# The store of the attention accumulator moves from the edge stage into the merge of the carried segments

### What does this kernel compute?

```python
attn_score = jnp.sum(aw_q_edge * k[row_idx], axis=-1)
score = attn_score * (relation_pri[etype] / SQRT_DK)
m = jax.ops.segment_max(score, col_idx, num_segments=n)
ex = jnp.exp(score - m[col_idx])
denom = jax.ops.segment_sum(ex, col_idx, num_segments=n)
alpha = ex / denom[col_idx]
agg = jax.ops.segment_sum(alpha[..., None] * msg_edge, col_idx, num_segments=n)
```

### Which lines change?

The accumulator becomes a tile that lives through both stages. `attention_edges` no longer stores it; VectorE waits for its last add. In `merge_carried` ScalarE's first instructions store it in three parts (partitions 0 to 64, 64 to 112 and 112 to 126), and GpSimd's gathers wait for all three beside the index. Nothing else differs.

```diff
--- before.py
+++ after.py
@@ -874,7 +874,7 @@
     ch.link(v.tensor_copy(packed[:], packed_f[:]))
 
 
-def attention_edges(nc, sem, psum, bank, c, dram):
+def attention_edges(nc, sem, psum, bank, c, dram, acc):
 
 
     CHUNK = 16
@@ -886,7 +886,6 @@
             return [sem(f"ae_{nm}{s}") for s in range(SLOTS)]
 
         qb = sbt("q", [P, NB, D])
-        acc = sbt("acc", [P, NB, CW])
         kv = sbt("kv", [P, SLOTS, G, 2 * D])
         chunk = sbt("chunk", [P, 2 * CHUNK, 3, G])
         index = sbt("index", [P, SLOTS, G], I32)
@@ -912,7 +911,7 @@
         multiplied, swept, edge_far = slots("multiplied"), slots("swept"), slots("edge_far")
         factors = slots("factors")
         sum_made, sum_added, sum_copied = (sem(f"ae_{n}") for n in ("sum_made", "sum_added", "sum_copied"))
-        carry_stored, acc_stored, gate = sem("ae_carry_stored"), sem("ae_acc_stored"), sem("ae_gate")
+        carry_stored, gate = sem("ae_carry_stored"), sem("ae_gate")
         t_gate = sem("ae_tensor_gate")
         chunk_in, index_ready, col_ready = (sem(f"ae_{n}") for n in ("chunk_in", "index_ready", "col_ready"))
         block = ctx.enter_context(nc.Block())
@@ -954,10 +953,6 @@
                     chunk_load(n + 1)
                 with sp.Fori(first + 1, first + CHUNK // SLOTS) as i:
                     rows(i)
-            sp.wait_ge(sum_added, GROUPS * PACK)
-            for a, b in ((0, 112), (112, BW)):
-                sp.dma_start(dram["sums"][0:NB * BW].rearrange("(b p) n -> p b n", p=BW)[a:b], acc[a:b]).then_inc(acc_stored, 16)
-            sp.wait_ge(acc_stored, 32)
 
         @block.gpsimd
         def _(g):
@@ -1059,6 +1054,7 @@
             for s in range(SLOTS):
                 turn(ITER - 1, s, s + 1 < SLOTS, True, True)
             turn(ITER, 0, False, False, True)
+            v.wait_ge(sum_added, GROUPS * PACK)
 
         @block.scalar
         def _(a):
@@ -1193,7 +1189,7 @@
 TOP = NB * BW - 1
 
 
-def merge_carried(nc, sem, psum, bank, c, dram):
+def merge_carried(nc, sem, psum, bank, c, dram, acc):
 
 
     with ExitStack() as ctx:
@@ -1222,6 +1218,7 @@
             "m_ready", "m_turned", "swept", "m_back", "dw_ready", "w_ready", "scaled", "hots_ready")
         dab_ready, ab_ready, added, kept, merged, scattered = sems(
             "dab_ready", "ab_ready", "added", "kept", "merged", "scattered")
+        acc_stored = sem("mc_acc_stored")
         CUTS = (0, 4, 8, RB)
         rows_in = [sem(f"mc_rows_in{n}") for n in range(3)]
         block = ctx.enter_context(nc.Block())
@@ -1250,6 +1247,7 @@
         def _(g):
             g.memset(zrow[:], 0.0).then_inc(zeroed, 1)
             g.wait_ge(indexed, 1)
+            g.wait_ge(acc_stored, 48)
             for b in range(RB):
                 g.indirect_dma_start(out=node[:, b, :], out_offset=None, in_=dram["sums"],
                                      in_offset=bass.IndirectOffsetOnAxis(ap=gi[:, b:b + 1].bitcast(U32), axis=0)).then_inc(node_in, 16)
@@ -1263,6 +1261,8 @@
 
         @block.scalar
         def _(a):
+            for first, end in ((0, 64), (64, 112), (112, BW)):
+                a.dma_start(dram["sums"][0:NB * BW].rearrange("(b p) n -> p b n", p=BW)[first:end], acc[first:end]).then_inc(acc_stored, 16)
             a.wait_ge(dw_ready, 1)
             a.activation(w[:], dw[:], ACT.Exp).then_inc(w_ready, 1)
             a.wait_ge(dab_ready, 2)
@@ -3155,8 +3155,9 @@
         stage(node_tables, nc, psum, bank, c, dram, args["x"], dict(
             k=gnn0["k_linears"], q=gnn0["q_linears"], v=gnn0["v_linears"], att=gnn0["relation_att"],
             msg=gnn0["relation_msg"], pri=gnn0["relation_pri"]), mix0["Wqkv"], mix0["Wout"], wmix)
-        stage(attention_edges, nc, psum, bank, c, dram)
-        stage(merge_carried, nc, psum, bank, c, dram)
+        with nc.sbuf_tensor("node_acc", [P, NB, CW], F32) as acc:
+            stage(attention_edges, nc, psum, bank, c, dram, acc)
+            stage(merge_carried, nc, psum, bank, c, dram, acc)
         stage(after_attention, nc, psum, bank, c, wmix, dict(
             a=gnn0["a_linears"], skip=gnn0["skip"], bout=mix0["bout"]), dram, x1, dinv)
         score, row_rs, row_shift = (sb(n, [P, NT]) for n in ("score", "row_rs", "row_shift"))
```

### What did one profiled run look like?

How to read it: one execution, slowest core, us unless ns; L and a number is a source line. 1 busy time by engine, 2 the same in 40 slices (tenths; PEclk the granted TensorE clock), 3 DMA queues, 4 the chain that set the end, 5 groups by cost and what they waited for, 6 DMA issues and landing times. The chain is left out here.

```text
span 7651.1 us, 115968 instructions
## 1 busy us (share of the span) xinstructions
PE 5462.3 (71%) x28511; PEld 4221.7 (55%) x28512; DVE 4672.0 (61%) x10456; ACT 3013.2 (39%) x7416; POOL 3606.8 (47%) x3759
## 2 busy tenths in 40 slices
PE   2999688888888885638565566555551675899999
PEld 1455466666666664437444444444441554788888
DVE  4555599999999996453444445454544998533333
ACT  0454377777777775122122222222220000233333
POOL 1222377777777774621577777777773000000000
PEclk8999899999999998869556665555555887799999
DMA  6455588888888887531322222333334786300000
GB/s 155 182 215 200 203 265 265 265 264 267 266 265 265 265 265 198 159 103 58 88 64 60 60 64 66 79 84 79 80 82 58 256 263 208 103 13 14 11 14 10
DMA packets 540173, 1124.68 MB, mean 147 GB/s; under 512 B 122908, under 2 KB 274499, under 8 KB 533199
## 3 DMA queue, kind: packets, MB, share of 16 engines
q0 software_dynamic: 216416, 661.79, 28.9%
q1 hardware_dynamic: 299864, 438.79, 18.0%
q10 hardware_dynamic: 23680, 21.44, 0.9%
HBM read 851.59 MB, written 277.90 MB: 148 GB/s over the span
## 5 line engine op out<-in xcount | busy, mean ns | idle before, releaser
L2189 POOL DMA_INDIRECT g_row<-y,g_index x1664 | 1614.0, 970 | 527.7 <-issue 506.5
L965 POOL DMA_INDIRECT ae_kv<-edge_table,ae_index x1664 | 1579.6, 949 | 551.4 <-issue 503.6
L2208 PE MATMUL psum<-g_row,g_hot 128*128 128x64 f32 x3328 | 669.1, 386 | 846.9 <-issue 779.2
L1183 PE MATMUL psum<-ae_kv,ae_edge_hot 128*128 128x266 f32 x3328 | 861.1, 402 | 401.9 <-DVE ae_kv L1043 280.0
L2208 PEld LDWEIGHTS psum<-g_row,g_hot 128*128 128x128 f32 x3328 | 647.4, 297 | 885.8 <-issue 803.9
L1183 PEld LDWEIGHTS psum<-ae_kv,ae_edge_hot 128*128 128x128 f32 x3328 | 602.2, 191 | 653.4 <-issue 362.7
L1152 PE MATMUL psum<-ae_q,ae_node_hot 128*128 x3328 | 780.9, 388 | 52.8 <-DMA ae_q<-queries 49.8
L1152 PEld LDWEIGHTS psum<-ae_q,ae_node_hot 128*128 128x128 f32 x3328 | 620.3, 191 | 139.3 <-issue 53.9
L3059 ACT ACTIVATE em_h<-psum,experts_affine 128x256 f32<-128x256 f32 x800 | 407.9, 560 | 626.7 <-PE psum L3020 442.2
L2387 DVE TENSOR_TENSOR g_acc<-g_acc,g_step_sums 128x64 f32 x832 | 190.0, 228 | 636.0 <-ACT g_step_sums L2285 382.5
L1102 ACT ACTIVATE ae_edge_hot<-iota,ae_col 128x128 f32<-128x128 f32 x1664 | 509.0, 388 | 72.7 <-issue 72.4
(11 more groups left out here) (587 smaller groups left out, 10222.2 us busy)
## 6 DMA issues: line engine op xcount, KB each, us to landing
ae_node_hot<-rel_rows SPq DMA_DIRECT2D x208, 512.0 KB, 5.3
edge_hots<-g_keep SPq DMA_DIRECT2D x208, 356.0 KB, 2.3
gn_hots<-edge_hots SPq DMA_DIRECT2D x208, 356.0 KB, 5.3
gn_row<-source_places SPq DMA_DIRECT2D x208, 256.0 KB, 5.5
ae_kv<-edge_table,ae_index POOLq DMA_INDIRECT x1664
g_row<-y,g_index POOLq DMA_INDIRECT x1664
pair_sums<-gn_out SPq DMA_DIRECT2D x624, 4.0 KB
x_sorted<-nt_x SPq DMA_DIRECT2D x52, 128.0 KB, 2.0
```

What stands on the lines that cost most here:

```text
L965: g.indirect_dma_start(out=kv[:, s, n, :], out_offset=None, in_=dram["table"], in_offset=bass.IndirectOffsetOnAxis(ap=index[:, s, n:n + 1] ...
L1183: ins = t.matmul(bank[4 + m % 2][:, 0:CW], ohs[:, n, :], kv[:, s, n, KC:2 * D], start=n % 2 == 0, stop=n % 2 == 1)
L2189: g.indirect_dma_start(out=row[:, m, n, :], out_offset=None, in_=table, in_offset=bass.IndirectOffsetOnAxis(ap=index[:, m, n:n + 1].bitcas ...
L2208: ins = t.matmul(bank[m][:, n // 2 * W:(n // 2 + 1) * W], hot[:, m, n, :], row[:, m, n, :], start=n % 2 == 0, stop=n % 2 == 1)
```

### How long did it take before?

| | |
|---|---|
| time, median of 3 | 7650.78 us (7647.15 to 7657.27) |
| profiled execution, its own time | 7652.63 us |
| its span in the profile | 7651.1 us |
| mean granted TensorE clock | 0.818 |
| busy share PE / DVE / ACT / POOL | 71% / 61% / 39% / 47% |
| the stretch from the accumulator's last add to the first load of `after_attention` | 3015.65 to 3107.46 us |
| DMAs of the gathered node rows, issue to landing | 2.4 to 3.3 us, median 2.5 us |

### What happened to the run time?

Run time stayed within half a per cent, up by 0.14%.

The changed kernel takes 7664.69 us against 7653.94 us (medians of 40 executions each); the ratio is 1.0014, with a 95% interval of 1.0009 to 1.0019. That is about 11 us slower; 7648 us had been forecast, between 7639 and 7658.

The account below looks back on a forecast made before the run. The prediction took the merge to be bound by the gathers, which wait for the whole store, and the chain behind them. Of some 27 us uncovered about 3 us would reach the end, giving 7648 us, between 7639 and 7658.

Parts of the forecast that it names:

- some 27 us uncovered: Merge start: beginning at about 3018.5 instead of 3045.41 puts loads, hot tables and scans under the store; about 3 us reach the end.
- the store isn't shorter: Accumulator's store: still about 28 us for 6.70 MB at about 306 GB/s, and the gathers wait for all three parts.
- Sharing with the merge's loads: DMA engines during the store: the merge's 2.6 MB of loads cost 0 to 8.7 us, so the store lands between 3046.5 and 3055.
- The way the kernel would get slower: Merge: 4-byte-key loads and store delay each other some 14 us; store lands at about 3060, rows at 3080, about 7657 us.
- The chain behind the gathers: Merge: thirteen gathers take 19 us unstretched, 22 us stretched; VectorE reads rows at about 3071 instead of 3074.11, nothing shorter behind.
- The idea of the prediction: Whole merge: the gathers still wait for the whole store, so of some 27 us uncovered only about 3 us reach the end.
- within 0.2%: Whole kernel time: 93% chance of within 0.2%, 4% of faster by over 0.2%, 3% of slower by over 0.2%.

### Why was the prediction wrong?

The prediction was that the merge's loads and scans go under the store, that GpSimd's gathers of the node rows still wait for the whole store, and that of some 27 us uncovered about 3 reach the end. The time went up by 11 us instead. The main cause is that the change also cuts the store at partition 64. With the cut of before (0 to 112 and 112 to 126) and all else as changed, the stretch from the accumulator's last add to the next stage took 92.0 us, as before (92.2), where the changed kernel took 104.4; and the kernel before with nothing but the new cut took 108.7. In times, the first came out at 1.0005 of the kernel before (0.9993 to 1.0017) and the second at 1.0016 (1.0005 to 1.0027).

- **The step that failed: "the store isn't shorter", taken as 28 us.** The length of the old two-part store was carried over to the new three-part one, which was put at no cost. The parts 0 to 64 and 64 to 112 each lie on one side of partition 64, and where almost nothing ran beside it such a part moved at 189 to 195 GB/s, a part from 0 to 112 at 296 to 304. At the old place, with nothing beside it, the new cut made the store and its barriers 45.75 us instead of 29.73. In the merge it made the way from the store's issue to the first gather 48.0 us instead of 36.8.
- The Trainium skill, page "SBUF — State Buffer", section "Door 1: The DMA port swizzle", says that partitions 0 to 63 reach only half of the 16 ports that DMAs use and 64 to 127 the other half, and gives 196 GB/s for 0..63 and 328 for 0..127 at 1 MiB. The trace agrees for 0 to 64, with 190 GB/s for the store's own bytes; for all 128 partitions no run here has a store, and 0 to 112 moved at 296.
- **Sharing with the merge's loads, forecast at 0 to 8.7 us, came out at the top of its range.** With the two-part store in the merge 36.8 us passed from issue to first gather; the same store alone took 29.7 us with the two barriers' 2 us in it, so sharing cost about 9 us, an estimate across two kernels. With the three parts it cost only 3.0 (48.0 us against 45.0 with the large loads held back). Beside the loads the two stores moved at much the same rate, 182 and 177 GB/s; the one fell to it from 304, the other from 190.
- **The way the kernel would get slower was seen, but with the wrong mechanism and price.** It was said that loads and store might hold each other up by 14 us, until about 3060. The store held the gathers until 3066.99, 20 us longer than the 28 us, and 11.2 of these 20 went when the cut was undone.
- **The chain behind the gathers was right.** From the first gather to VectorE's first reading of the gathered rows 19.1 us passed; 19 had been forecast for thirteen gathers that nothing stretches. Behind it nothing got shorter, since ScalarE's copies of the totals stand behind the exponent that needs the gathered rows: from that reading to the next stage's first load 34.4 us, before 33.4.
- **The idea of the prediction, that the overlap is worth almost nothing, held once the cut was undone**: 92.0 and, in a second execution, 93.6 us against 92.2, and with the first part across partition 64 (32 to 96, then 0 to 32 and 96 to 126) 90.8. The 3 us that were to reach the end can't be seen in these. The merge's end hangs on the gathers, these hang on the whole store, and the loads that now start earlier slow it.
- **Two smaller things.** The forecast counted from 7650.78 us, the median of three executions; over forty the kernel before takes 7653.94, so 3.2 us of the 16.7 between forecast and measurement lie in the base. And that the kernel stayed within 0.2%, as was given 93%, is luck: 0.2% are 15 us, more than the 11 us of a mechanism that the prediction didn't have.

The sum closes: VectorE reads the gathered rows 12.0 us later (3086.13 against 3074.11), 0.9 us of which the edge stage was late already (its last add at 3016.12 against 3015.22), and the chain behind grew by 1.1: 12.0 - 0.9 + 1.1 = 12.2 us, the growth of the stretch.

### What carries over to other kernels?

When a store is moved, read how its parts are cut as well: a part that lies on one side of partition 64 moved at about two thirds of the rate of one from 0 to 112 (190 against 296 GB/s here), so don't cut at 64. The cut at 112 alone and a first part from 32 to 96 cost nothing here (stretches of 92.0 and 90.8 us); a cut by columns wasn't tried. Work put under a transfer that the stage's critical wait still needs in whole gained nothing by starting earlier (92.0 us against 92.2), and its own loads lengthened that transfer (by about 9 us). A DMA share near 1 doesn't say that the engines are at their rate: it read 0.92 at 195 GB/s and 1.06 at 347.

### What did the runs show of the hardware that was not expected?

- The rate of a store followed the side of SBUF that it read and not its queue: with almost nothing beside them, one-sided parts moved at 191 GB/s on SyncE's queue and 190 on ScalarE's, parts from 0 to 112 at 296 and 304. A part from 32 to 96 moved at 246 with loads beside it.
- Beside loads on the other queue the side mattered little: the part 0 to 64 kept 177 GB/s and the part 0 to 112 182, while the loads took 170 and 157.
- A load of 6.5 KB in 4-byte pieces, queued behind the carried rows, was slow beside such a store: the next keys were issued at 3025.59 and used at 3052.36, VectorE idling 13.2 us for them at the end; with the store in two parts 3021.83 to 3041.39, with 6.6 us of idling. How much of it the queue in front makes isn't shown; before, with no store beside it, 7.2 us passed and VectorE didn't wait.
